# One more slot for the signs, one less for the adjacency tiles, in a graph-attention layer

## The chip, the core and the metric

One core of one Trainium2 chip runs the whole kernel. The metric is device time in microseconds (us) of one execution; the median over the timed runs is what is compared. "Profiled execution" is one further execution recorded by the hardware profiler: all rows below come from it.

## What is computed

One layer of graph attention followed by an MLP, for N = 8192 nodes with 512 features, all in float32:

```python
h = layernorm(x, ln1_g, ln1_b);  Wh = h @ W            # W: 512 x 64
e = f_src[:, None] + f_dst[None, :]                    # two dot products of Wh with a
e = where(e >= 0, e, 0.2 * e)
att = softmax(where(adj > 0, e, -9e15), axis=1)        # adj: 8192 x 8192 int32
x = x + (att @ Wh) @ fc_w.T + fc_b
h2 = layernorm(x, ln2_g, ln2_b)
return x + gelu(h2 @ fc1_w.T + fc1_b) @ fc2_w.T + fc2_b   # hidden width 1024
```

The adjacency matrix (256 MB of int32) has to be read once. The kernel never forms the softmax: exp(leaky(e)) splits into a product of a row factor and a column factor, with one pair of factors for e >= 0 and another for e < 0. So what is needed of each element is a three-valued sign, masked by adj: +0.5 (edge, e >= 0), -0.5 (edge, e < 0) or 0 (no edge). Two matrices of 0 and 1 made from it are multiplied with prepared weights.

## The kernel before

**Blocks and steps.** The rows of the output are done in NB = 16 blocks of BLK = 512 rows (ib = 0 to 15). In a block the 8192 neighbours pass in NQ = 32 steps (q = 0 to 31); a step is PAIR = 2 tiles of 128 neighbours by 512 rows, a [128, 1024] tile. The running number of a step over the whole kernel is k = ib * NQ + q.

**The way of one step.**
1. SyncE (SP) loads the adjacency tile (512 KB) into a ring of RA = 4 slots: `load_adj`, L322 to L326. It first waits until VectorE has masked step k - 4, the slot's last user.
2. VectorE (DVE) `sign(q)`, L699 to L709: two TENSOR_SCALARs (L704) compare a broadcast row of scores with the neighbour's score and write +0.5 or -0.5 in bf16 into a ring of RS = 2 slots. It first waits until ScalarE has read step k - 2.
3. DVE `mask_sign(q)`, L711 to L718: one SCALAR_TENSOR_TENSOR (L716) multiplies the signs with (adj > 0), in place.
4. ScalarE (ACT) makes `mpos` and `mneg` (L523, L524) from the masked sign, in rings of RM = 4 slots.
5. TensorE (PE) `attention(q)`, L887 to L912: four matmuls (L897, L898) for each step, and after every odd step eight more for the denominators (L907).

**Order on VectorE.** DVE's program is written out: `sign(0)`, and then for each q: `mask_sign(q)`, `sign(q + 1)`, and what else stands at this q. The order holds whatever the rings' sizes are.

**The MLP of earlier rows.** While block ib passes, the rows of block ib - 1 get their fc and layernorm and those before them their MLP. Each block has two halves, q = 0 to 15 and q = 16 to 31, and c = q mod 16 is the place in a half. Tables written by hand (`FC1_AT`, `FC2_AT`, `GELU_AT`, `SPLIT_AT`, `X2_AT`, `XN_AT`, `XT_AT` and others) say at which c of which engine a piece of the MLP of 256 rows stands. The pieces named below are:
- PE: `fc1` (L953), `fc2` (L969), fc (L931), the transposes (L942).
- ACT: two GELUs for each hidden tile (L531, L533), `h_hi` (L540).
- GpSimd (POOL): `m_lo` (L446), `rstd` (L441), and the bias added to a loaded x (L436) at c = 6.
- DVE: rows and statistics (L763 to L771) at c = 8 and 11, `normalise` (L776) and `low_half` (L782), and `finish_rows` (L789) at c = 15, which first waits for the last `fc2` of its 256 rows.

POOL runs its program in order: at c = 12 it has two `m_lo` behind the `rstd` of c = 11, and that `rstd` waits for DVE's statistics.

**Order on SyncE.** All transfers go through SP's queue in program order, and SP stands still at each wait. At each q it calls `load_adj(ib, q)` first. With four slots this call passes when DVE has masked step q - 4. At c = 5 of each half it stores finished rows (L377, 512 KB) out of an `x2` buffer, and at c = 6 it waits until that store has landed (L383, shown as L384 in the profile) and then loads the next x into the same buffer (L385, 512 KB). `load_adj` of c = 7 stands behind both. The store and its wait exist from block 2 on (`has_store`). At q = 24 three broadcast loads of 256 KB (L365, L370) follow. In block 0 SP also loads fc1's weights (L349, 2 MB, behind `load_adj(10)`), which DVE needs at L654 after `mask_sign(10)`, and fc2's (L353, 2 MB, behind `load_adj(21)`), after a wait for PE's bias matmuls (L990, the last at q = 17).

Blocks 16 and 17 have no attention: they finish the MLP of the last rows.

Of the kernel before, what the change touches and what calls it, by code (L numbers as in the profile page):

```python
# [7 lines left out]
ALU = mybir.AluOpType  # L8
# [4 lines left out]
BF16 = mybir.dt.bfloat16  # L13
I32 = mybir.dt.int32
# [12 lines left out]
BLK = 512  # L27
# [1 line left out]
TB = BLK // P  # L29
PAIR = 2  # L30
NQ = NT // PAIR
RA = 4
RM = 4
RS = 2
DQ = 2
RX = 4
SUB = 256
# [40 lines left out]
def gat_layer(nc, x, adj_tiles, w, w_t, a, fc_wt, fc_b, ln1_g, ln1_b, ln2_g, ln2_b,  # L78
# [9 lines left out]
    with ctx:  # L88
# [6 lines left out]
        def sem(name):  # L95
            return ctx.enter_context(nc.semaphore(name))
# [40 lines left out]
        def part(start, kib):  # L137
            return arena[:, start * KIB:(start + kib) * KIB]
# [9 lines left out]

        sact = part(24, 2)[0:NT, 0:3 * P].rearrange("p (c n) -> p c n", c=3)

        adj_ring = part(0, 16).bitcast(I32).rearrange("p (r n) -> p r n", r=RA)
        sign_ring = part(16, 4).bitcast(BF16).rearrange("p (r n) -> p r n", r=RS)
        s_bc = part(20, 4).rearrange("p (r n) -> p r n", r=2)
        a_bc = part(24, 2)
        c_bc = part(26, 2)
# [85 lines left out]

        adj_in = [sem(f"adj_in{i}") for i in range(RA)]
        s_in = [sem("s_in0"), sem("s_in1")]
# [4 lines left out]
        signed = sem("signed")  # L248
        masks = sem("masks")
# [53 lines left out]
        def _(sp):  # L303
# [16 lines left out]
                                 ).then_inc(xin_in[par], 16)  # L320

            def load_adj(ib, q):  # L322
                sp.wait_ge(signed, ib * NQ + (q + 1))
                sp.dma_start(adj_ring[:, q % RA, :],
                             adj_tiles[bass.ds(ib, 1), q].rearrange("b p n -> (b p) n")
                             ).then_inc(adj_in[q % RA], 16)  # L326

            for q in range(RA):
                load_adj(0, q)
# [8 lines left out]
            def block_sp(ib, par, attn, steps):  # L338
                first = isinstance(ib, int) and ib == 0
                for q in range(NQ):  # L340
                    half, c = divmod(q, HALF)
                    back, front = steps[half]
                    n = 2 * ib - 3 + half
                    if attn and not (first and q < RA):
                        load_adj(ib, q)
# [108 lines left out]
        def _(act):  # L454

            act.sem_inc(masks, 2 * RS)
            act.sem_inc(wh_sb, 4)
# [42 lines left out]
            def high_weights(p):  # L500

                tiles = slice(p * WT, (p + 1) * WT)
                for c, wdst in enumerate((wpos, wneg)):
                    if p == 0:
                        act.wait_ge(full0_made, c + 1)
                    else:
                        act.wait_ge(full_made, 2 * (p - 1) + c + 1)
                    act.copy(wdst[:, tiles, 0:F], full[c][:, tiles, :]).then_inc(hi_copied, 1)

            def block_act(ib, par, attn, steps):  # L510

                act.activation(warm[:, 1:2], warm[:, 0:1], ACT.Gelu)
                for q in range(NQ):
                    half, c = divmod(q, HALF)
                    back, front = steps[half]
                    n = 2 * ib - 3 + half
                    if isinstance(ib, int) and ib == 0 and q in WEIGHTS_AT:
                        high_weights(WEIGHTS_AT.index(q))
                    if attn:
                        act.wait_ge(signed, ib * NQ + (q + (RA + 1)))  # L520
                        act.wait_ge(masks_free, ib * NQ + (q + 1))
                        src = sign_ring[:, q % RS, :]
                        act.activation(mpos[:, q % RM, :], src, ACT.Relu, scale=2.0).then_inc(masks, 1)  # L523
                        act.activation(mneg[:, q % RM, :], src, ACT.Relu, scale=-2.0).then_inc(masks, 1)  # L524
                    for h in range(HT):
                        if back and c == GELU_AT[h]:
                            act.wait_ge(f_ps, n * HT + (h + 2))
                            act.wait_ge(m_made, n * HT + (h + 1))
                            act.wait_ge(m_free, n * HT + (h + 1))

                            act.activation(gl[:, h % 2, :], ps_f[h % 2][:, 0:SUB], ACT.Gelu,  # L531
                                           bias=fc1_bias[:, h:h + 1])
                            act.activation(m_hi[:, h % 2, :], ps_f[h % 2][:, 0:SUB], ACT.Gelu,  # L533
                                           bias=fc1_bias[:, h:h + 1]).then_inc(gelu_made, 1)
                    for t in range(TS):
                        if front and c == HI_AT[t]:
                            act.wait_ge(xt2, n * TS + (TS + t + 2))
                            if t == 0:
                                act.wait_ge(f_ps, n * HT + (HT + 1))
                            act.copy(h2_hi[:, :, t * P:(t + 1) * P],  # L540
                                     ps_x[:, :].rearrange("p (k n) -> p k n", k=KT)).then_inc(h2hi_made, 1)

            blocks(act, block_act)


        @block.vector
        def _(dve):
# [73 lines left out]
            for i in range(3):  # L621
                for c, ddst in enumerate((den_pos, den_neg)):
                    src = bd[:, c, :] if i == 0 else cols[:, c, :]
# [3 lines left out]
                if i < 2:  # L627
                    for c, ddst in enumerate((den_pos, den_neg)):
                        src = bd[:, c, :] if i == 0 else cols[:, c, :]
# [68 lines left out]

            def sign(ib, par, q):  # L699

                dve.wait_ge(masks, ib * (2 * NQ) + (2 * q + 2))
                for u in range(PAIR):
                    j = PAIR * q + u
                    ins = dve.tensor_scalar(sign_ring[:, q % RS, u * BLK:(u + 1) * BLK], s_bc[:, par, :],  # L704
                                            negd[:, j:j + 1], 0.5, ALU.is_ge, ALU.subtract)
                ins.then_inc(sign_made, 1)
                if q == NQ - 1:
                    dve.wait_ge(sign_made, ib * NQ + NQ)
                    dve.sem_inc(s_free, 1)  # L709

            def mask_sign(ib, q):  # L711

                k = ib * NQ + q
                dve.wait_ge(sign_made, k + 1)
                dve.wait_ge(adj_in[q % RA], ib * (16 * NQ // RA) + 16 * (q // RA + 1))
                dve.scalar_tensor_tensor(out=sign_ring[:, q % RS, :], in0=adj_ring[:, q % RA, :], scalar=0.0,  # L716
                                         in1=sign_ring[:, q % RS, :], op0=ALU.is_gt, op1=ALU.mult
                                         ).then_inc(signed, 1)  # L718

            def epilogue(ib, q):  # L720
# [103 lines left out]
        def _(pe):  # L824
# [33 lines left out]
            for k in range(KT):  # L858
                ins = pe.matmul(ps_wa[:, 2 * k:2 * k + 2], w_rows[:, k * P:(k + 1) * P], a2[:, :],
                                start=True, stop=True)  # L860
# [18 lines left out]
            for t in range(NT):  # L879
                ins = pe.matmul(ps_wh[0][0:F, 0:1], wh_all[:, t, :], ones[:, 0:1], start=(t == 0), stop=(t == NT - 1))  # L880
            ins.then_inc(mean_ps, 1)
            pe.wait_ge(exps_set, 4)
            for c in range(2):
                ins = pe.transpose(ps_misc[0:NT, c * P:(c + 1) * P], ac[:, c, :], ident[:, :])
            ins.then_inc(ac_ps, 1)

            def attention(ib, q):  # L887
                pe.wait_ge(masks, ib * (2 * NQ) + (2 * q + 6))
                if isinstance(ib, int) and ib == 0 and q % (WT // PAIR) == 0:
                    pe.wait_ge(weights_made, q // (WT // PAIR) + 1)  # L890
                if q == 0:
                    pe.wait_ge(attn_ps_free, ib + 1)
                r = q % RM
                for u in range(PAIR):
                    j = PAIR * q + u
                    cut = slice(u * BLK, (u + 1) * BLK)
                    pe.matmul(ps_pos[:, :], wpos[:, j, :], mpos[:, r, cut], start=(j == 0), stop=(j == NT - 1))  # L897
                    pe.matmul(ps_neg[:, :], wneg[:, j, :], mneg[:, r, cut], start=(j == 0), stop=(j == NT - 1))  # L898

                if q % DQ == DQ - 1:  # L900
                    for p in range(q - DQ + 1, q + 1):
                        for c, (m, dw) in enumerate(((mpos, den_pos), (mneg, den_neg))):
                            for u in range(PAIR):
                                j = PAIR * p + u
                                o = 32 * (2 * c + u)
                                half = m[:, p % RM, u * BLK:(u + 1) * BLK].bitcast(BF16)[:, 1::2]
                                ins = pe.matmul(ps_den[o:o + 3, :], dw[:, j, :], half, start=(p == 0),  # L907
                                                stop=(p == NQ - 1), tile_position=(0, o))
                    ins.then_inc(masks_free, DQ)
                if q == NQ - 1:  # L910
                    pe.wait_ge(masks_free, ib * NQ + (NQ + RM))
                    pe.sem_inc(attn_ps, 1)  # L912
# [125 lines left out]
```

## Time and profile before

| | |
|---|---|
| time, median of 3 runs | 1810.69 us (1810.41 to 1811.13) |
| profiled execution, its time | 1811.12 us |
| its span, first to last instruction | 1809.3 us |
| granted TensorE clock, mean | 0.975 |
| busy: PE, DVE, ACT, POOL | 1672.7, 1588.0, 1297.7, 455.9 us |
| DMA | 338.5 MB, mean 187 GB/s |

The profiled execution took 1.8 us beyond its span, and 0.4 us more than the median of the timed runs. Busy shares are means over the whole span and so mix the first 130 us (layernorm and projection), blocks 0 and 1 with little or no MLP, fourteen alike blocks of about 99 us, and a last stretch without attention. Times in rows are from the span's start, and each row starts with a start and a duration unless its group says otherwise.

### The profile page before, as it was taken

The page shows a single profiled execution, that of the slowest core. Times are in us where ns is not written, and L with a number is a line of the kernel's source. Part 1 is how long each engine was busy: PE and PEld are TensorE (multiplying, and loading weights), DVE is VectorE, ACT ScalarE, POOL GpSimd, SP SyncE. Part 2 cuts the span into 40 slices and gives each one's busy share as a digit, 9 for nine tenths or more (in the row PEclk, how much of TensorE's full clock was granted, in tenths as well). Part 3 has the DMA queues.
Part 4 walks back from the last instruction along what each step waited for, and adds up shares of the span by engine and source line. Part 5 has one row for each costly group of instructions (what it writes and reads, how often), then busy time and mean ns, then how long its engine had stood idle before and what let it go on. Part 6 is the DMA issues. An engine that isn't in the chain of part 4 may idle for free.

```text
span 1809.3 us, 28066 instructions
## 1 busy us (share of the span) xinstructions
PE 1672.7 (92%) x10254; PEld 1232.8 (68%) x10286; DVE 1588.0 (88%) x2405; ACT 1297.7 (72%) x1733; POOL 455.9 (25%) x414
## 2 busy tenths in 40 slices
PE   6976679999999999999999999999999999999998
PEld 5873336766776767677667767676776677676777
DVE  7869899999989899999999999999999999989931
ACT  3546578777877777777778777777777787777822
POOL 1130102222223232222212222322232222322222
PEclk9977689999999999999999999999999999999999
DMA  5515666565556656565666556565656555555510
GB/s 201 196 56 199 216 205 215 182 225 186 192 189 193 208 194 215 182 224 178 224 188 199 192 175 213 192 216 182 226 177 226 188 191 192 199 197 198 181 47 24
DMA packets 96105, 338.53 MB, mean 187 GB/s; under 512 B 11747, under 2 KB 12067, under 8 KB 93926
## 3 DMA queue, kind: packets, MB, share of 16 engines
q1 hardware_dynamic: 95974, 336.82, 55.7%
q8 instruction: 78, 1.28, 0.3%
q14 instruction: 53, 0.43, 0.1%
HBM read 319.90 MB, written 16.88 MB: 186 GB/s over the span
## 4 chain that ended last, share of the span: by engine, by line
PE 46%; DVE 34%; issue 11%; POOL 4%; ACT 3%; DMA 1%; SPq 0%; DVEq 0%; ACTq 0%; PEldq 0%; POOLq 0%
PE bank L969 14%; DVE arena L704 13%; DVE arena L716 10%; PE bank L953 8%; PE bank L897 6%; PE bank L898 6%; PE bank L907 4%; PE bank L850 3%; POOL rstd L441 2%; DVE stats L766 2%; POOL m_lo L446 2%; DVE arena L763 2%; PE bank L836 1%; ACT mneg L524 1%; PE bank L942 1%
## 5 line engine op out<-in xcount | busy, mean ns | idle before, releaser
L716 DVE SCALAR_TENSOR_TENSOR arena<-arena 128x1024 bf16<-128x1024 int32 x512 | 690.0, 1348 | 27.7 <-DMA arena<-in_adj_tiles 9.1
L523 ACT ACTIVATE mpos<-arena 128x1024 fp32r<-128x1024 bf16 x512 | 542.6, 1060 | 232.3 <-DVE arena L716 228.1
L524 ACT ACTIVATE mneg<-arena 128x1024 fp32r<-128x1024 bf16 x512 | 536.3, 1048 | 0.0
L704 DVE TENSOR_SCALAR arena<-arena,negd 128x512 bf16<-128x512 f32 x1024 | 512.7, 542 | 22.1 <-ACT mneg L524 19.1
L897 PE MATMUL bank<-mpos,wpos 128*128 128x512 f32 x1024 | 449.1, 439 | 67.0 <-ACT mneg L524 38.5
L446 POOL TENSOR_TENSOR m_lo<-arena,m_hi 128x256 fp32r<-128x256 f32 x256 | 216.1, 849 | 835.7 <-ACT m_hi L533 835.7
L898 PE MATMUL bank<-mneg,wneg 128*128 128x512 f32 x1024 | 411.0, 401 | 0.0
L897 PEld LDWEIGHTS bank<-mpos,wpos 128*128 128x128 f32 x1024 | 197.6, 193 | 158.4 <-ACT mneg L524 76.5
L531 ACT ACTIVATE arena<-bank,fc_bias 128x256 f32<-128x256 f32 x256 | 118.8, 464 | 185.5 <-PE bank L953 140.7
L969 PE MATMUL bank<-fc_hi,m_hi 128*128 128x512 f32 x512 | 224.6, 439 | 27.3 <-POOL m_lo L446 26.3
L898 PEld LDWEIGHTS bank<-mneg,wneg 128*128 128x128 f32 x1024 | 198.9, 194 | 42.7 <-issue 11.1
L969 PE MATMUL bank<-fc_hi,m_lo 128*128 128x512 f32 x512 | 201.4, 393 | 0.0
L969 PE MATMUL bank<-fc_lo,m_hi 128*128 128x512 f32 x512 | 201.2, 393 | 0.0
L953 PEld LDWEIGHTS bank<-h_hi,fc_hi 128*128 128x128 f32 x1024 | 145.1, 189 | 54.7 <-issue 46.5
L953 PE MATMUL bank<-h_hi,fc_hi 128*128 128x256 f32 x1024 | 172.0, 290 | 5.5 <-PE bank L907 4.9
L969 PEld LDWEIGHTS bank<-fc_hi,m_hi 128*128 128x128 f32 x512 | 95.9, 187 | 114.2 <-issue 48.8
L441 POOL TENSOR_TENSOR rstd<-var_eps,minus_half 128x1 f32<-128x1 f32 x64 | 92.1, 1439 | 298.7 <-DVE var_eps L771 298.7
L953 PE MATMUL bank<-h_lo,fc_hi 128*128 128x256 f32 x1024 | 164.3, 283 | 0.0
L953 PE MATMUL bank<-h_hi,fc_lo 128*128 128x256 f32 x1024 | 164.0, 282 | 0.0
L907 PE MATMUL bank<-mneg,den_neg 128*3 128x512 bf16 x1024 | 162.0, 396 | 0.0
L907 PE MATMUL bank<-mpos,den_pos 128*3 128x512 bf16 x1024 | 162.0, 396 | 0.0
L953 PEld LDWEIGHTS bank<-h_lo,fc_hi 128*128 128x128 f32 x1024 | 140.7, 191 | 0.0
(113 smaller groups left out, 1693.6 us busy)
## 6 DMA issues: line engine op xcount, KB each, us to landing
arena<-in_adj_tiles SPq DMA_DIRECT2D x512, 512.0 KB, 3.9
xin<-in_x SPq DMA_DIRECT2D x16, 1024.0 KB, 4.8
arena<-in_x SPq DMA_DIRECT2D x32, 512.0 KB, 4.9
out<-arena SPq DMA_DIRECT2D x32, 512.0 KB, 5.4
arena<-sac_dram SPq DMA_DIRECT2D x49, 256.0 KB, 8.2
arena<-in_fc_wt SPq DMA_DIRECT2D x2, 2048.0 KB, 9.9
fcw<-in_fc_wt SPq DMA_DIRECT2D x2, 128.0 KB, 3.1
arena<-in_fc_b SPq DMA_DIRECT2D x1, 256.0 KB, 4.4
```

Of the source, the lines that this page charges most:

```text
L441: pool.tensor_tensor(rstd[:, t:t + 1], var_eps[:, t:t + 1], minus_half[:, t:t + 1], ALU.pow).then_inc(rstd2, 1)
L446: pool.tensor_tensor(m_lo[:, h % 2, :], gl[:, h % 2, :], m_hi[:, h % 2, :].bitcast(F32), ALU.subtract).then_inc(m_made, 1)
L523: act.activation(mpos[:, q % RM, :], src, ACT.Relu, scale=2.0).then_inc(masks, 1)
L524: act.activation(mneg[:, q % RM, :], src, ACT.Relu, scale=-2.0).then_inc(masks, 1)
L531: act.activation(gl[:, h % 2, :], ps_f[h % 2][:, 0:SUB], ACT.Gelu, bias=fc1_bias[:, h:h + 1])
L704: ins = dve.tensor_scalar(sign_ring[:, q % RS, u * BLK:(u + 1) * BLK], s_bc[:, par, :], negd[:, j:j + 1], 0.5, ALU.is_ge, ALU.subtract)
L716: dve.scalar_tensor_tensor(out=sign_ring[:, q % RS, :], in0=adj_ring[:, q % RA, :], scalar=0.0, in1=sign_ring[:, q % RS, :], op0=ALU.is_gt ...
L897: pe.matmul(ps_pos[:, :], wpos[:, j, :], mpos[:, r, cut], start=(j == 0), stop=(j == NT - 1))
L898: pe.matmul(ps_neg[:, :], wneg[:, j, :], mneg[:, r, cut], start=(j == 0), stop=(j == NT - 1))
L907: ins = pe.matmul(ps_den[o:o + 3, :], dw[:, j, :], half, start=(p == 0), stop=(p == NQ - 1), tile_position=(0, o))
L953: ins = pe.matmul(ps_f[h % 2][:, 0:SUB], wt[:, k, cut], v[:, k, :], start=(i == 0), stop=(i == 3 * KT - 1))
L969: ins = pe.matmul(ps_y[t][:, :], m[:, h % 2, cut], wt[:, h, :], start=False, stop=(h == HT - 1 and i == 2))
```

## The change

The sign ring gets three slots and the adjacency ring three. Three slots of 4 KB and three of 2 KB for each partition take the first 18 KB of the arena where 20 were taken before. 32 steps are not a multiple of three, so slots are counted by the step's running number k instead of by q; the waits on `adj_in` and on `masks` are rewritten in terms of k and RS with the same meaning. In the code before, blocks are already unrolled, so `ib` is a number in each call. No instruction and no transfer is added or removed. What changes in the waits:
- `load_adj(k)` waits for the mask of step k - 3 instead of k - 4.
- `sign(k)` waits for ACT's masks of step k - 3 instead of k - 2.

```diff
-RA = 4
+RA = 3
 RM = 4
-RS = 2
+RS = 3
...
-        adj_ring = part(0, 16).bitcast(I32).rearrange("p (r n) -> p r n", r=RA)
-        sign_ring = part(16, 4).bitcast(BF16).rearrange("p (r n) -> p r n", r=RS)
+        adj_ring = part(0, 12).bitcast(I32).rearrange("p (r n) -> p r n", r=RA)
+        sign_ring = part(12, 6).bitcast(BF16).rearrange("p (r n) -> p r n", r=RS)
...
             def load_adj(ib, q):
-                sp.wait_ge(signed, ib * NQ + (q + 1))
-                sp.dma_start(adj_ring[:, q % RA, :],
-                             adj_tiles[bass.ds(ib, 1), q].rearrange("b p n -> (b p) n")
-                             ).then_inc(adj_in[q % RA], 16)
+                k = ib * NQ + q
+                sp.wait_ge(signed, k + 1)
+                sp.dma_start(adj_ring[:, k % RA, :], adj_tiles[ib, q]).then_inc(adj_in[k % RA], 16)
...
-                        src = sign_ring[:, q % RS, :]
+                        src = sign_ring[:, (ib * NQ + q) % RS, :]
...
-                dve.wait_ge(masks, ib * (2 * NQ) + (2 * q + 2))
+                k = ib * NQ + q
+                dve.wait_ge(masks, 2 * k + 2)
...
-                    ins = dve.tensor_scalar(sign_ring[:, q % RS, u * BLK:(u + 1) * BLK], s_bc[:, par, :],
+                    ins = dve.tensor_scalar(sign_ring[:, k % RS, u * BLK:(u + 1) * BLK], s_bc[:, par, :],
...
-                dve.wait_ge(adj_in[q % RA], ib * (16 * NQ // RA) + 16 * (q // RA + 1))
-                dve.scalar_tensor_tensor(out=sign_ring[:, q % RS, :], in0=adj_ring[:, q % RA, :], scalar=0.0,
-                                         in1=sign_ring[:, q % RS, :], op0=ALU.is_gt, op1=ALU.mult
+                dve.wait_ge(adj_in[k % RA], 16 * (k // RA + 1))
+                dve.scalar_tensor_tensor(out=sign_ring[:, k % RS, :], in0=adj_ring[:, k % RA, :], scalar=0.0,
+                                         in1=sign_ring[:, k % RS, :], op0=ALU.is_gt, op1=ALU.mult
...
-                pe.wait_ge(masks, ib * (2 * NQ) + (2 * q + 6))
+                pe.wait_ge(masks, ib * (2 * NQ) + (2 * q + 2 + 2 * RS))
```

`signed` starts at RA and `masks` at 2 * RS, by the counts added at the start of DVE's and ACT's programs, so `signed >= k + 1` means "step k - RA is masked" and `masks >= 2 * k + 2` means "ACT has read step k - RS".

## Rows read from the trace of the kernel before

**Rows 1.** Busy time, block 3: length, then PE, PEld, DVE, ACT, POOL; clock

```profile
427.00:526.00 99.00, 95.54 (x581) 69.54 (x582) 91.74 (x135) 76.55 (x102) 27.00 (x24) 1.00 0.60 200
```

**Rows 2.** Who waited for whom, whole span: total us, times, longest

```profile
DVE arena L704 <- ACT mneg L524: 19.1, 17, 1.7
DVE arena L716 <- DMA arena<-in_adj_tiles: 9.1, 7, 4.5
SPq L384 <- DMA out<-arena: 91.0, 30, 3.9
```

**Rows 3.** PE and its weight loads in time, block 3, with idle before

```profile
471.18 0.50 PE L969 MATMUL bank<-fc_hi,m_hi 128*128 128x512 f32 x1 [1.72 <-POOL m_lo L446]
...
518.10 0.40 PE L898 MATMUL bank<-mneg,wneg 128*128 128x512 f32 x1
518.54 0.50 PE L969 MATMUL bank<-fc_hi,m_hi 128*128 128x512 f32 x1
```

**Rows 4.** DVE in time, block 3, first half (masks 1, 2 and 7)

```profile
428.56 1.29 DVE L789 TENSOR_TENSOR arena<-bank,arena 128x512 f32<-128x512 f32 x2 [1.41 <-PEq L974]
...
435.24 1.32 DVE L716 SCALAR_TENSOR_TENSOR arena<-arena 128x1024 bf16<-128x1024 int32 x1
...
437.87 1.21 DVE L716 SCALAR_TENSOR_TENSOR arena<-arena 128x1024 bf16<-128x1024 int32 x1
...
451.33 1.22 DVE L716 SCALAR_TENSOR_TENSOR arena<-arena 128x1024 bf16<-128x1024 int32 x1
```

**Rows 5.** DVE in time, block 3, second half (masks 17, 18, 23, 25)

```profile
483.63 1.22 DVE L716 SCALAR_TENSOR_TENSOR arena<-arena 128x1024 bf16<-128x1024 int32 x1
485.80 1.67 DVE L716 SCALAR_TENSOR_TENSOR arena<-arena 128x1024 bf16<-128x1024 int32 x1
...
498.10 1.23 DVE L716 SCALAR_TENSOR_TENSOR arena<-arena 128x1024 bf16<-128x1024 int32 x1 [0.83 <-DMA arena<-in_adj_tiles]
...
506.51 1.23 DVE L716 SCALAR_TENSOR_TENSOR arena<-arena 128x1024 bf16<-128x1024 int32 x1
508.71 0.88 DVE L704 TENSOR_SCALAR arena<-arena,negd 128x512 bf16<-128x512 f32 x2 [0.98 <-ACT mneg L524]
```

**Rows 6.** SP's issues in time, block 3 (x15, x2: merged, start of the first)

```profile
442.94 42.27 SPq L324 DMA_DIRECT2D arena<-in_adj_tiles  x15
...
485.32 0.36 SPq L377 DMA_DIRECT2D out<-arena  x1
...
491.12 1.94 SPq L324 DMA_DIRECT2D arena<-in_adj_tiles  x2
```

**Rows 7.** Adjacency loads, 131 to 1718 us: count, KB each, median us to landing

```profile
arena<-in_adj_tiles SPq DMA_DIRECT2D x508, 512.0 KB, 3.8
```

**Rows 8.** Landing: store, load behind x, second halves, blocks 2, 15; load 7, block 3

```profile
out<-arena SPq DMA_DIRECT2D x1, 512.0 KB, 5.3
arena<-in_adj_tiles SPq DMA_DIRECT2D x1, 512.0 KB, 7.2
...
out<-arena SPq DMA_DIRECT2D x1, 512.0 KB, 5.9
arena<-in_adj_tiles SPq DMA_DIRECT2D x1, 512.0 KB, 4.8
...
arena<-in_adj_tiles SPq DMA_DIRECT2D x1, 512.0 KB, 6.0
```

**Rows 9.** DVE in time, block 0: masks 6 and 7, fc1's weights, mask 22

```profile
153.10 1.23 DVE L716 SCALAR_TENSOR_TENSOR arena<-arena 128x1024 bf16<-128x1024 int32 x1
...
155.15 1.23 DVE L716 SCALAR_TENSOR_TENSOR arena<-arena 128x1024 bf16<-128x1024 int32 x1
...
164.66 2.74 DVE L654 TENSOR_SCALAR fc_hi<-arena,g 128x1024 fp32r<-128x1024 f32 x4 [1.11 <-DMA arena<-in_fc_wt]
...
205.07 1.23 DVE L716 SCALAR_TENSOR_TENSOR arena<-arena 128x1024 bf16<-128x1024 int32 x1 [4.50 <-DMA arena<-in_adj_tiles]
```

**Rows 10.** SP's issue of fc1's weights, block 0

```profile
154.79 0.39 SPq L349 DMA_DIRECT2D arena<-in_fc_wt  x1
```

## The prediction, made before the changed kernel ran

> **What bounds the kernel now.** I read four views. First the busy time by stretch: of the 99.0 us of block 3, PE is busy 95.54 and DVE 91.74 [rows 1]. PE is nearly full, DVE is close behind, so a delay on DVE costs time as soon as PE has to wait for it. Then who waited for whom: the wait that the longer sign ring eases, L704 for ACT, is 19.1 us over the whole span, and the wait that the shorter adjacency ring feeds, L716 for its tile, is 9.1 us, of which 4.5 stand in one place [rows 2]. Third the chain of waits and PE in time, block 3. The chain goes over DVE from `finish_rows` at 428.56 [rows 4] to the statistics of c = 11, over POOL's `rstd` and `m_lo`, and reaches PE at 471.18, where PE had stood still for 1.72 us. It then stays on PE until about 506, passes once more over ACT, DVE and POOL (through the wait at 508.71 [rows 5]), and meets PE at 518.54. There PE had hardly waited: 0.44 us lie between the starts of its last two matmuls, of which 0.40 is the earlier one's own duration [rows 3]. From there PE carries the chain to the next `finish_rows`, which waits for it 1.41 us in block 3 [rows 4]. So a block has two meeting points, one for each half. In the first half DVE is late and anything added to it goes through; in the second the two are level: a delay goes through, a gain does not. Last the issues of SP, because both rings meet there.
>
> **The sign ring, two to three slots.** It adds no work. It can only remove the wait for ACT: 19.1 us in 17 places, about one a block [rows 2]. In block 3 it is the 0.98 us at 508.71 [rows 5]: ACT stood in front of a GELU that waited for PE, and masks and DVE were late behind it. It lies in the second half, where PE gives back no more than the gap at 518.54: at least 0.04 us and at most 0.44, by the two readings of [rows 3]. I take 0.2 for each of 14 blocks as the most that comes back, 3 us, and only where no new wait stands in the way. DVE's order of work is written out, so a third slot lets it run no further ahead than it does, it only forgives a late ACT. In the first half this wait does not occur, so PE's 1.72 us stay. In block 1 there are two such waits, where PE is not held up by DVE. I take nothing for this edit in the sum.
>
> **The adjacency ring, four to three slots: the plain steps.** A tile is now asked for when step k - 3 is masked, and needed when mask k starts. Where DVE does nothing but signs and masks, a step is 2.05 us and a mask 1.23 [rows 9], so the cover is 3 * 2.05 - 1.23 = 4.9 us, where it was 7.0. The median landing is 3.8 us [rows 7]. Most loads stay hidden behind DVE's own work. Not hidden are those behind other transfers.
>
> **The same at the store, second half.** SP stores at c = 5 right after `load_adj(21)`, waits for the store to land, loads x, and only then issues `load_adj(23)`. That wait takes SP 91.0 us in 30 places [rows 2]. In block 3: mask 17 ends at 484.85, the store goes out at 485.32, load 23 at 491.12 [rows 6], and mask 23 starts at 498.10 after 0.83 us of waiting for its tile [rows 5]. Four slots are already one too few there. With three, `load_adj(21)` and with it the store wait for mask 18, whose end is 487.47, that is 2.62 us later [rows 5]. Everything behind moves along: store 487.94, load 23 at 493.74, mask 23 at 500.72. SP is held by a transfer here and not by the ring, which makes it the place where a lost slot counts in full. The sentence of the Trainium skill that bears on it (DMA: Bandwidth & Descriptors, "Anatomy of one DMA") is that a semaphore wait happens on the issuing sequencer before dispatch; by that rule the load behind the wait cannot start early, and the rows of SP agree: 5.80 us from the store to load 23 [rows 6].
>
> What of the 2.62 us reaches the path? From mask 23 to mask 25 DVE took 8.41 us [rows 5]; some 2 us of it are DVE slowed while POOL adds the bias (L436), and this part shrinks when DVE comes later, by a few tenths, so I take 8.1: mask 25 at 508.8. It takes 1.2, so `sign(26)` starts at 510.0 instead of 508.71: 1.3 us late, as half the delay fills the wait for ACT. Block 3 is one of the slow ones: from its store to mask 23 are 12.78 us [rows 5, 6], of which 12.2 are the landings of the store and of load 23. Over the 14 blocks with a store this sum runs from 10.5 to 12.5 with a mean of 11.55; the first (5.3 + 7.2) and the last (5.9 + 4.8) are shown [rows 8]. At the mean the delay is 1.3 - 0.65 = 0.65 us. Times 14: 9 us. Ends: 0, if the new loads land as the fastest do, and 14 * 1.6 = 22, if they land as those of block 2.
>
> **The same, first half.** Mask 1 ends at 436.56 and mask 2 at 439.08 [rows 4], so store, x and load 7 move by 2.52 us. Load 7 went out at 442.94 [rows 6] and landed 6.0 us later [rows 8]; it now goes out at 445.46 and lands at 451.5, against 451.33 when mask 7 wants it [rows 4]. With the landings of the 14 blocks one by one the new wait is 0 to 1.05 us, 0.5 in the mean, and it goes through in full because DVE is the late one here. 14 * 0.5 = 7 us. Ends: 0 and 14 * 1.05 = 15.
>
> **Block 0.** fc1's 2 MB are issued behind `load_adj(10)`, which now waits for mask 7 instead of 6: 155.15 - 153.10 = 2.05 us later [rows 9]. DVE already waited 1.11 us for them, 9.87 us after their issue [rows 9, 10], so all 2.05 reach it, and PE waits for masks in this block. The same edit moves fc2's 2 MB: they wait for mask 18 or for PE's bias matmuls, whichever is later; the two are within 0.2 us of each other. Behind them tile 22 was 4.50 us late [rows 9], and stays so. 2.2 us in all; 1 to 3 as ends. In block 1 there is no store, and its x load waits for nothing: 0.
>
> **Sum.** 9 + 7 + 2.2 = 18 us on the profiled 1811.12 gives 1829.1. The median of the timed runs was 0.43 lower, so 1828.7, rounded to 1829.
>
> **Rivals.**
> 1. *The transfer is hidden anyway.* For it: the median landing of 3.8 us is below the cover of 4.9 [rows 7, 9]. All that is then left is block 0, +2.2, against up to 3 us from the sign ring: 1810.7 + 2.2 - 3 to 1810.7 + 2.2, about 1812. It needs new landings behind the store like the shortest of before, 10.5 us together, in nearly all blocks. Against it: the mean of the 14 blocks is 11.55, and of the 7 waits for tiles [rows 2] six stand in such second halves, with four slots. The Trainium skill says under Best Practices (Trainium Kernel Development and Optimization) to double-buffer so that DMA and compute overlap; by it three slots are one more than needed and this rival is right. The trace agrees for most loads and not for the one behind x.
> 2. *Faster: the wait for ACT comes back.* If DVE's late signs set the second half's pace more than PE's gap shows, because matmuls of PE that look busy are stretched, the 14 blocks give back up to 0.98 each: 14 us, 1797. It decides if DVE's new waits for tiles stay under that 0.98 in most blocks and PE shortens in turn. For it: the chain does run through that wait. Against it: PE's 0.04 to 0.44 us at 518.54 [rows 3].
> 3. *Every pass loses the whole step.* If the landings get longer because loads now go out closer together (load 24 and the three broadcasts follow load 23 within 3 us instead of 4), nothing is absorbed and both halves lose 2.6 and 2.5: 14 * 5.1 + 2.2 = 74 us, 1884. Against it: the same bytes pass, and a fully hidden first half would have to become fully exposed.
> 4. *The change does nothing*, since SP is seldom held by the ring. Against it: the store's issue follows mask 17's end by 0.47 us [rows 5, 6]: it is held by the ring. It is part of rival 1.
>
> **Numbers.** 0.2% of this kernel, 3.6 us, is about what its measurement can tell from no change. My forecast in its width (1815 to 1848: its upper end is the sum of the upper ends, 22 + 15 + 2.2 = 39 us, less 2) 0.74. Rival 1: 0.12, nearly all within 0.2%. Rival 2: 0.06. Rival 3 and what lies between it and the forecast: 0.08. Slower 0.82, within 0.2% 0.11, faster 0.07 (rival 2 and a little of rival 1). The range that holds 8 in 10 takes in the forecast and the upper half of rival 1: 1813 to 1848.
>
> **What would show it.** The wait of L716 for its tile should grow from 9.1 us to some 45 to 70: about 2.5 to 3 in each second half at mask 23, 0 to 1 in each first half at mask 7, both between a store and its x load. SP's issue of the load behind x should follow the same store by 5.8 us as now, but the store should come 2.5 us later in the block. The wait for ACT at `sign(26)` should be gone. PE's wait for `m_lo` should grow to about 2.2 in the first half and to 0.7 to 1.5 in the second, and a block last 100.3 us instead of 99.15. Block 0 should end 2.2 us later. I am wrong if the waits at masks 7 and 23 are there and PE's waits do not grow (a slack of DVE that I did not see), if the landings behind the store differ from those of before, or if other steps wait for tiles, which would say that 4.9 us of cover are too few.

## The result, and the profile after

The changed kernel takes 1842.1 us in the median (1839.94 to 1850.12, 4 runs), beside 1810.55 us for the kernel before. The ratio is 1.0184, 95% interval 1.0153 to 1.0216: slower by 28 to 39 us. 1829 was forecast, in a range of 1813 to 1848. The profiled execution took 1839.94 us, its span is 1838.2 us and its mean granted clock 0.968.

The page of the changed kernel, busy time, the chain that ended last, and one group of instructions (after its count: busy us, mean ns of one, idle us before it, and what ended that idle time; line numbers of ACT, POOL and SP are one lower than before):

```profile
span 1838.2 us, 28066 instructions
PE 1686.7 (92%) x10254; PEld 1243.3 (68%) x10286; DVE 1583.5 (86%) x2405; ACT 1299.8 (71%) x1733; POOL 460.2 (25%) x414
...
DVE 36%; PE 26%; issue 16%; DMA 15%; POOL 4%; SPq 1%; ACT 1%; DVEq 0%; ACTq 0%; PEldq 0%; POOLq 0%
...
L716 DVE SCALAR_TENSOR_TENSOR arena<-arena 128x1024 bf16<-128x1024 int32 x512 | 694.2, 1356 | 73.0 <-DMA arena<-in_adj_tiles 55.7
```

The same third line, the chain that ended last, in the kernel before:

```profile
PE 46%; DVE 34%; issue 11%; POOL 4%; ACT 3%; DMA 1%; SPq 0%; DVEq 0%; ACTq 0%; PEldq 0%; POOLq 0%
```

The instructions are the same in number and DVE even works 4.5 us less. Transfers had 1% of the chain that ended last and now have 15%. Who waited for whom, whole span of the changed kernel (total us, times, longest):

```profile
DVE arena L716 <- DMA arena<-in_adj_tiles: 55.7, 48, 7.1
...
DVE arena L704 <- ACT mneg L523: 1.2, 1, 1.2
...
SPq L383 <- DMA out<-arena: 99.2, 30, 4.3
...
PE bank L969 <- POOL m_lo L445: 44.4, 32, 1.8
```

PE's wait for `m_lo` in the kernel before:

```profile
PE bank L969 <- POOL m_lo L446: 26.3, 19, 1.8
```

Against [rows 2], 17.9 us of waits for ACT went and 46.6 us of waits for tiles came. PE's wait for `m_lo` grew by 18 us, nearly all of it in the second halves (1.31 us each on average, where none was listed before). One second half as an example: block 3, DVE and then SP in time.

```profile
496.80 1.23 DVE L716 SCALAR_TENSOR_TENSOR arena<-arena 128x1024 bf16<-128x1024 int32 x1
...
499.13 1.22 DVE L716 SCALAR_TENSOR_TENSOR arena<-arena 128x1024 bf16<-128x1024 int32 x1 [0.32 <-DMA arena<-in_adj_tiles]
...
502.42 1.23 DVE L716 SCALAR_TENSOR_TENSOR arena<-arena 128x1024 bf16<-128x1024 int32 x1 [1.27 <-DMA arena<-in_adj_tiles]
...
505.73 1.23 DVE L716 SCALAR_TENSOR_TENSOR arena<-arena 128x1024 bf16<-128x1024 int32 x1 [0.81 <-DMA arena<-in_adj_tiles]
...
514.14 1.23 DVE L716 SCALAR_TENSOR_TENSOR arena<-arena 128x1024 bf16<-128x1024 int32 x1
515.29 0.88 DVE L704 TENSOR_SCALAR arena<-arena,negd 128x512 bf16<-128x512 f32 x2
516.20 1.65 DVE L716 SCALAR_TENSOR_TENSOR arena<-arena 128x1024 bf16<-128x1024 int32 x1
...
534.75 1.29 DVE L789 TENSOR_TENSOR arena<-bank,arena 128x512 f32<-128x512 f32 x2 [1.46 <-PEq L974]
```

```profile
493.82 0.36 SPq L376 DMA_DIRECT2D out<-arena  x1
495.99 0.33 SPq L325 DMA_DIRECT2D arena<-in_adj_tiles  x1
500.38 0.33 SPq L384 DMA_DIRECT2D arena<-in_x  x1
500.75 0.91 SPq L325 DMA_DIRECT2D arena<-in_adj_tiles  x2
```

These are masks 20 to 23, then 25, `sign(26)` and mask 26, and the `finish_rows` that ends the half, which began with the one at 486.26. Waits stand at masks 21, 22 and 23; the forecast had only the last of them. SP stores at 493.82, 7.56 us into the half, where it was 4.94 us before ([rows 6] and the start of that half at 480.38): 2.62 us later, as forecast. It then stands until 500.38, and load 23 goes out at 500.75, 6.93 us behind the store, where it was 5.80 in this block before; over the 14 blocks this distance is 6.54 us on average where it was 6.18. Load 23 then lands a little sooner (5.66 us for 5.82), and the landings of the store and of load 23 together take 11.75 us for 11.54. At the end of the chain PE waits, changed kernel, same half:

```profile
525.52 0.51 PE L969 MATMUL bank<-fc_hi,m_hi 128*128 128x512 f32 x1 [1.15 <-POOL m_lo L445]
```

At this place the gap was too small to be listed [rows 3].

**Where the 28.8 us of the profiled executions went.** Cut at the `finish_rows` of DVE (L789), which stand at the end of each half; a length is the difference of two starts.

| stretch | before | after | difference | forecast |
|---|---|---|---|---|
| start to block 2 | 329.19 | 332.24 | +3.05 | +2.2 |
| 14 first halves | 727.29 | 735.68 | +8.39 | +7 |
| 14 second halves | 663.19 | 680.58 | +17.39 | +9 |
| rest, after 1719.67 and 1748.50 | | | 0 | 0 |

The 8.39 us look like the forecast's 7 and are in large part something else. The waits at mask 7 are there, in nine halves and 4.9 us in all. This is the longest, in block 6:

```profile
760.18 1.23 DVE L716 SCALAR_TENSOR_TENSOR arena<-arena 128x1024 bf16<-128x1024 int32 x1 [0.98 <-DMA arena<-in_adj_tiles]
```

Nine first halves lasted 51.66 to 52.54 us, against 51.77 to 51.83 in 13 of 14 before. The other five, four of them with a wait, lasted 53.59 to 53.83. One of them in stretches, changed kernel, first half of block 2 (length, PE, PEld, DVE, ACT, POOL; the number after POOL's is the granted clock):

```profile
371.00:373.00 2.00, 2.00 (x16) 1.78 (x15) 1.77 (x5) 2.00 (x5) 0.39 (x1) 1.00 0.64 246
373.00:375.00 2.00, 0.31 (x2) 0.00 (x0) 2.00 (x5) 1.58 (x3) 2.00 (x2) 1.00 0.27 33
375.00:378.00 3.00, 2.88 (x7) 2.30 (x8) 2.97 (x5) 0.72 (x1) 0.76 (x2) 0.55 0.41 153
378.00:380.00 2.00, 2.00 (x14) 1.00 (x14) 1.99 (x2) 1.99 (x4) 0.91 (x1) 0.82 0.73 260
```

PE stood 1.8 us for `m_lo`, and then ran at 0.5 of its clock, 1.2 GHz, for 3 to 4 us. The kernel before has such a stretch once (the first half of block 9, 53.83 us), the changed one five times, each at the same place, behind the wait for `m_lo`. The one stand before such a stretch in the kernel before is a little longer than its other 13, which are 1.70 to 1.73 us:

```profile
1066.69 0.50 PE L969 MATMUL bank<-fc_hi,m_hi 128*128 128x512 f32 x1 [1.80 <-POOL m_lo L446]
```

Below, a half with such a stretch is called a dropped half.

### The profile page after: what moved, and what is told of

It reads as the page before. It is cut to its first block, busy times and chain, and to the rows that moved or that the text cites. A ratio compares the mean times of both kernels' runs of the same rounds, so it can differ in the third digit from the quotient of the medians.

```text
span 1838.2 us, 28066 instructions
## 1 busy us (share of the span) xinstructions
PE 1686.7 (92%) x10254; PEld 1243.3 (68%) x10286; DVE 1583.5 (86%) x2405; ACT 1299.8 (71%) x1733; POOL 460.2 (25%) x414
## 4 chain that ended last, share of the span: by engine, by line
DVE 36%; PE 26%; issue 16%; DMA 15%; POOL 4%; SPq 1%; ACT 1%; DVEq 0%; ACTq 0%; PEldq 0%; POOLq 0%
DVE arena L704 15%; DVE arena L716 10%; PE bank L969 9%; DMA arena<-in_adj_tiles 8%; DMA out<-arena 6%; PE bank L850 3%; PE bank L897 3%; PE bank L898 3%; PE bank L953 2%; POOL rstd L440 2%; DVE stats L766 2%; DVE arena L763 2%; PE bank L907 2%; POOL m_lo L445 2%; PE bank L836 1%
## 5 line engine op out<-in xcount | busy, mean ns | idle before, releaser
L716 DVE SCALAR_TENSOR_TENSOR arena<-arena 128x1024 bf16<-128x1024 int32 x512 | 694.2, 1356 | 73.0 <-DMA arena<-in_adj_tiles 55.7
L445 POOL TENSOR_TENSOR m_lo<-arena,m_hi 128x256 fp32r<-128x256 f32 x256 | 231.1, 907 | 838.3 <-ACT m_hi L532 838.3
L953 PEld LDWEIGHTS bank<-h_hi,fc_hi 128*128 128x128 f32 x1024 | 144.8, 190 | 55.7 <-issue 46.3
```

Of the source, the lines that this page charges most:

```text
L445: pool.tensor_tensor(m_lo[:, h % 2, :], gl[:, h % 2, :], m_hi[:, h % 2, :].bitcast(F32), ALU.subtract).then_inc(m_made, 1)
L716: dve.scalar_tensor_tensor(out=sign_ring[:, k % RS, :], in0=adj_ring[:, k % RA, :], scalar=0.0, in1=sign_ring[:, k % RS, :], op0=ALU.is_gt ...
L953: ins = pe.matmul(ps_f[h % 2][:, 0:SUB], wt[:, k, cut], v[:, k, :], start=(i == 0), stop=(i == 3 * KT - 1))
```

## The experiments

Ratios are against the kernel before, run on the same chip. The start of the kernel differs from execution to execution whatever the kernel: the first mask of block 0 stands at 130.30 in the profile before, at 130.75 in that of the changed kernel and at 134.30 in another. So I read mechanisms from the lengths of the halves, and times from the medians.

### One ring at a time

The adjacency ring of three alone:

```diff
-RS = 3
+RS = 2
...
-        sign_ring = part(12, 6).bitcast(BF16).rearrange("p (r n) -> p r n", r=RS)
+        sign_ring = part(12, 4).bitcast(BF16).rearrange("p (r n) -> p r n", r=RS)
```

> The changed kernel with its adjacency ring of three and a sign ring of two again. Theory A (the shorter adjacency ring makes the whole loss, at the loads that stand behind the wait for a store; the third sign slot gives nothing): as the changed kernel, 1838 to 1850 us, waits of mask 23 for its tile of about 2.3 us in each second half. Theory B (the longer sign ring itself costs or gives something): off the changed kernel by more than 4 us, below 1835 if it costs, above 1852 if it saves.

Measured: 1845.97 us (1841.58 to 1849.77), ratio 1.0177 (1.0142 to 1.0212). The 14 second halves last 681.62 us together, the changed kernel's 680.58, and mask 23 waits 2.28 us for its tile on average. Theory A holds: the adjacency ring alone makes the loss, and beside it the third sign slot moves nothing that the runs can tell. This kernel too has five first halves of 53.4 to 54.0 us.

The sign ring of three alone, with four adjacency slots (the arena of the changed kernel rearranged; the bias row reads `fcw2`, so fc_b is left out):

```diff
-RA = 3
+RA = 4
...
+        adj_ring = part(0, 16).bitcast(I32).rearrange("p (r n) -> p r n", r=RA)
+        sign_ring = part(16, 6).bitcast(BF16).rearrange("p (r n) -> p r n", r=RS)
+        s_bc = part(22, 4).rearrange("p (r n) -> p r n", r=2)
+        a_bc = part(26, 2)
+        c_bc = part(42, 2)
...
+        fcb_bc = fcw2[:, :]
+        row3 = a_bc[0:3, :]
```

> The kernel before with a sign ring of three and its adjacency ring of four. There is no room for both in the arena: the row of fc_b is left out, the bias addition of GpSimd reads another resident tile of the same shape and type in its place, and two broadcast rows of block 0 are loaded at step 30 and not at 24. Theory A: PE gives back at most 0.04 to 0.44 us for each second half, so 1804 to 1811 us, and the 19 us of waits of the sign for ScalarE go to nearly nothing. Theory B (the wait for ScalarE was on the path in full): 1792 to 1799 us.

Measured: 1805.88 us (1802.51 to 1820.25), ratio 0.9957 (0.993 to 0.9985). Second halves last 47.04 us where they lasted 47.35, first halves 51.73 where they lasted 51.80. No wait of a sign for ACT is left. To see whether the layout did this, the same with `RS = 2` and `part(16, 4)`:

> Control of the run with four adjacency and three sign slots: the same layout, left-out fc_b row and moved loads of block 0, with a sign ring of two. If the third sign slot gave the 0.4%, this is as the kernel before, 1809 to 1812 us, with second halves of 47.35 us. If the layout or the moved loads gave it, it is as that run, 1803 to 1806 us.

Measured: 1815.04 us (1808.29 to 1825.53), ratio 1.0005 (0.9978 to 1.0033), halves of 51.79 and 47.37 us. So the third sign slot, alone, gives 0.4 us a block, 5 us in all and 0.4% by the ratio. The two ratios' intervals just touch (0.9978 and 0.9985), so it is the lengths of the halves that show it. Theory A of the gain holds in kind: it is a small part of the 19 us of waits. A part of what DVE wins is lost again at once: `sign(26)` starts 1.1 us earlier on average, but mask 26 then takes 1.64 us for 1.23, for a reason that the delays below bring out.

### The wait for the store

One line, in the changed kernel and in the kernel before: x is loaded at c = 7, so the adjacency load of c = 7 goes out ahead of the wait.

```diff
-LOAD_AT = 6
+LOAD_AT = 7
```

> The changed kernel with the x load and its wait for the store one place later, behind the adjacency load of c = 7. Theory A (SyncE standing at the store is what makes three slots too few): the waits for tiles at masks 7 and 23 go, the second halves return from 48.6 to about 47.4 us, and the time to 1812 to 1822 us, the rest being block 0 and the clock. Theory C (three slots are too few for the plain landing of 3.7 us plus what other loads add, wherever the store stands): the waits move to masks 8 and 24 or stay, and the time is 1830 us or more.

Measured: 1811.47 us (1806.82 to 1822.24), ratio 0.9997 (0.9972 to 1.0023). This one line takes back the whole loss against the kernel before. Theory A holds for the time; for the place of the waits theory C was partly right, as the rows show. Changed kernel with x at c = 7, waits over the span, and masks 22 to 24 of block 3 with the end of the half:

```profile
DVE arena L716 <- DMA arena<-in_adj_tiles: 28.8, 35, 5.2
```

```profile
499.95 1.22 DVE L716 SCALAR_TENSOR_TENSOR arena<-arena 128x1024 bf16<-128x1024 int32 x1 [0.71 <-DMA arena<-in_adj_tiles]
502.48 1.23 DVE L716 SCALAR_TENSOR_TENSOR arena<-arena 128x1024 bf16<-128x1024 int32 x1
505.84 1.43 DVE L716 SCALAR_TENSOR_TENSOR arena<-arena 128x1024 bf16<-128x1024 int32 x1 [0.81 <-DMA arena<-in_adj_tiles]
...
531.60 1.29 DVE L789 TENSOR_TENSOR arena<-bank,arena 128x512 f32<-128x512 f32 x2 [1.18 <-PEq L974]
```

35 waits of 28.8 us are left, 5.2 of them in one place of block 0. None stands at masks 7 or 23; they are at masks 21 and 22, as in the changed kernel, and at mask 24. So three slots are too few for these tiles, wherever SP waits for the store. But in the second halves they cost little: this half lasts 47.03 us (531.60 from 484.57), less than the 47.37 before, and all 14 together 1.7 us more than with four adjacency slots and the same sign ring (below). With a tile or two late by under a microsecond, as in most of these halves, DVE stays inside the slack of the second half; with the 2.6 us of the store's shift it does not.

The same line in the kernel before:

> The kernel before with the x load one place later. Theory A: with four slots SyncE's stand at the store costs nothing on the path, since ScalarE's wait absorbs it; the waits for tiles of 0.6 to 1.1 us at mask 23 go and the time stays within 2 us of 1810. Theory D (the second half is set by these waits already in the kernel before): 1802 us or less.

Measured: 1809.47 us (1806.59 to 1817.35), ratio 0.9976 (0.9954 to 0.9997). Behind block 0 no mask waits for a tile, and every second half lasts 47.34 to 47.43 us as before. Theory A holds for the blocks. The ratio's interval ends just below 1; the profile shows no second half that got faster, so what the few us come from is not shown.

And with four adjacency and three sign slots:

> Four adjacency and three sign slots (fc_b's row left out as before) and the x load one place later. If the third sign slot's gain is limited by ScalarE and TensorE and not by tiles, blocks stay at 98.8 us and the time at 1803 to 1807 us; if the waits for tiles that were left (0.2 to 1.9 us) cost, it is 2 us or more faster.

Measured: 1802.38 us (1800.93 to 1809.53), ratio 0.9932 (0.9908 to 0.9955): halves of 51.7 and 47.01 us, blocks of 98.7. No tile waits behind block 0. The median is 3.5 us under that with x at c = 6, but the intervals of the ratios overlap and the halves of the two profiles differ by only 1.5 us in all, so whether the tiles' waits cost is not settled. It is the fastest version, but it has no room for fc_b's row in this form. It also tells what the shorter adjacency ring still costs when x is moved and the sign ring is the same: the ratio is 0.9997 with three slots and 0.9932 with four, with intervals apart. That is some 9 us by the medians, of which the two profiles show 4. Of the complete versions, the kernel before with x at c = 7 has the lowest median, 1809.47 us; its interval overlaps that of the changed kernel with x at c = 7.

### A delay of mask 23 and of mask 7 by itself

To price a late DVE without touching a ring or a transfer, I put a reduction of known length ahead of a mask, in the kernel before with x at c = 7. For mask 7 the condition is `q == 7` and 5 tiles (640 elements) are read.

```diff
                 ins.then_inc(sign_made, 1)
+                if ib >= 2 and q == 23:
+                    dve.wait_ge(sign_made, ib * NQ + q + 1)
+                    dve.tensor_reduce(dmax[:, 0:1], wpos[:, 0:20, :].bitcast(F32).rearrange("p t f -> p (t f)"),
+                                      AX_X, ALU.max).then_inc(carrier, 1)
```

> The kernel before with the x load one place later, so that no mask waits for its tile, and in blocks 2 to 15 a maximum over 2560 elements on VectorE (about 2.7 us, its result unused) ahead of mask 23. It gives the delay of mask 23 without any change of a ring or a transfer. Theory F (the forecast's step: VectorE's time from mask 23 to mask 25 shrinks when it comes late, since GpSimd's bias addition stands still): about 8.1 us from mask 23 to 25 and a second half of 47.7 to 47.8 us, 1815 us. Theory G (ScalarE's GELUs stand behind the delayed masks, so GpSimd's bias addition is late too and the slowing comes with it): 8.4 us from mask 23 to mask 25 as in the changed kernel, a second half of 48.3 to 48.7 us and 1823 to 1828 us.

Measured: 1826.46 us (1823.64 to 1835.46), ratio 1.0064 (1.0038 to 1.0089). The second halves last 48.60 us instead of 47.35 and PE waits 1.22 us for `m_lo` at the second meeting point, as in the changed kernel. Block 3 of this kernel, DVE from the added reduction to mask 26, then POOL:

```profile
504.11 2.82 DVE L709 TENSOR_REDUCE dmax<-wpos 128x1 f32<-128x2560 f32 x1
506.85 1.55 DVE L720 SCALAR_TENSOR_TENSOR arena<-arena 128x1024 bf16<-128x1024 int32 x1
...
515.17 1.22 DVE L720 SCALAR_TENSOR_TENSOR arena<-arena 128x1024 bf16<-128x1024 int32 x1
516.32 0.87 DVE L704 TENSOR_SCALAR arena<-arena,negd 128x512 bf16<-128x512 f32 x2
517.23 1.65 DVE L720 SCALAR_TENSOR_TENSOR arena<-arena 128x1024 bf16<-128x1024 int32 x1
```

```profile
507.28 3.72 POOL L436 TENSOR_TENSOR arena<-arena 128x512 f32<-128x512 f32 x2
515.33 1.50 POOL L441 TENSOR_TENSOR rstd<-var_eps,minus_half 128x1 f32<-128x1 f32 x1 [4.33 <-DVE var_eps L775]
516.78 1.02 POOL L446 TENSOR_TENSOR m_lo<-arena,m_hi 128x256 fp32r<-128x256 f32 x1
```

Neither theory was right about the place. From mask 23 to mask 25 are 8.32 us: DVE's slowing by the bias addition shrinks with a delay much as in the forecast, and L436 starts 18.9 us after mask 16 as it does without the delay. The size was Theory G's, and the extra stands two instructions later. POOL's `m_lo` follows `rstd`, which follows DVE. In the kernel before it ran mostly while DVE stood still for ACT (0.98 us, up to 508.71 [rows 5]):

```profile
508.11 0.74 POOL L446 TENSOR_TENSOR m_lo<-arena,m_hi 128x256 fp32r<-128x256 f32 x1
```

Now DVE has no such pause, `m_lo` falls into mask 26, and both take longer: mask 26 1.65 us for 1.23, `m_lo` 1.02 for 0.74. The changed kernel shows the same 1.65 at 516.20 above. So does the kernel with four adjacency and three sign slots, where nothing is late: 1.64 and 1.01 us on average. What the three have in common is that DVE's pause is gone.

The Trainium skill (GPSIMD Engine Reference, "Key points") names the contention: GpSimd shares its SBUF interfaces with VectorE, which shows for DVE instructions with two SBUF inputs, as L716 is, or in a 2-port mode. The trace agrees, by the 0.42 us on mask 26. That this sharing is the cause is not tested by itself; what the runs show is that both instructions take longer in each kernel in which they overlap.

The shorter one, ahead of mask 7:

> The kernel before with the x load one place later, and in blocks 2 to 15 a maximum over 640 elements on VectorE (about 0.7 us, result unused) ahead of mask 7: a delay in the first half with no change of a ring or a transfer. Theory A: the first half passes it on, 51.8 to 52.5 us for each half, 10 us in all, 1819 to 1821 us. Theory H (a longer wait of TensorE for m_lo in the first half also brings on the drops of its granted clock to 1.2 GHz, 5 of 14 first halves in the changed kernel against 1 of 14 before): 3 or more of the 14 first halves at 53.5 us or more, and 1823 to 1828 us. If the drops come by chance: one.

Measured: 1829.29 us (1828.1 to 1830.67), ratio 1.0075 (1.0049 to 1.0102). The delay passes through (theory A): undisturbed first halves last 52.46 us instead of 51.80, with 0.82 us of added work. And six of the 14 last 53.98 to 54.03 us (theory H). The kernel before took 1816.28 us on this chip, so the ratio says more than the median: it makes 13.6 us on 1810.7, or 1824 us, in theory H's range. PE's stand for `m_lo` hardly grew, to 1.78 to 1.80 us in 13 halves where it was 1.73 with x at c = 7 alone; it begins 0.6 us later in the half instead. So theory H is right that the drops come with the delay, but not by a longer wait. One of these in stretches, block 3:

```profile
473.00:475.00 2.00, 1.47 (x6) 1.21 (x7) 2.00 (x3) 1.14 (x2) 1.18 (x2) 0.94 0.79 270
475.00:478.00 3.00, 3.00 (x14) 1.26 (x12) 2.61 (x4) 2.42 (x4) 1.50 (x1) 0.50 0.46 137
478.00:480.00 2.00, 2.00 (x15) 1.70 (x12) 1.62 (x3) 2.00 (x3) 0.25 (x1) 0.96 0.78 258
```

Both together:

> Both delays, ahead of masks 7 and 23. Theory A with H: the sum of the two, 1836 to 1842 us, close to the changed kernel less its loss in block 0, with 3 or more first halves at a dropped clock. Theory A without H: 1835 us or less, one dropped half.

Measured: 1851.87 us (1848.96 to 1855.39), ratio 1.0201 (1.0163 to 1.0239). First halves of 52.46 us or, in ten of 14, of 54.0; second halves of 48.55. It is 10 us above the expectation, by more dropped halves than I had put in and by a chip on which the kernel before took 1816.28. Two delays of DVE on four slots come to the size of the whole change, 1.0201 beside 1.0184, and the second halves match it (679.5 us together, 680.6 in the changed kernel). That the totals agree so well is partly luck: the first halves last 749.9 us together and not 735.7, since all 14 are delayed and ten dropped, and block 0 is not delayed.

### Block 0

```diff
-STAGE1_AT = 10
+STAGE1_AT = 9
-STAGE2_AT = 21
+STAGE2_AT = 20
```

> The changed kernel with the x load one place later and, in block 0, the two loads of MLP weights one step earlier, which sets them where four slots had them. If the shorter ring costs 2 us in block 0 through these two loads, the wait for fc1's weights returns from 2.8 to about 1.1 us and the time is 2 to 3 us under the version without it (1811.5). If block 0's loss is only noise of the start, no difference.

Measured: 1811.87 us (1809.19 to 1821.94), ratio 0.9997 (0.9973 to 1.0021): no difference to the version without it. The wait moved instead of going: fc1's weights are in time, and tile 10, now behind their 2 MB, comes 4.61 us late. So this does not tell what three slots cost in block 0. The rows of the changed kernel tell which waits grew, for one execution: fc1's weights come 3.04 us late for 1.11, tile 22 7.10 for 4.50.

```profile
167.29 2.74 DVE L653 TENSOR_SCALAR fc_hi<-arena,g 128x1024 fp32r<-128x1024 f32 x4 [3.04 <-DMA arena<-in_fc_wt]
...
209.75 1.23 DVE L716 SCALAR_TENSOR_TENSOR arena<-arena 128x1024 bf16<-128x1024 int32 x1 [7.10 <-DMA arena<-in_adj_tiles]
```

## Why the prediction was right, and where its sizes were off

- **Direction, mechanism and main place: right.** SP's stand at the store is what makes three slots lose. Shown by the one line that moves the x load, which brings 1842.1 back to 1811.5, and by the adjacency ring alone, which loses as much as the whole change.
- **Mask 23: right to 0.2 us.** By the forecast it starts on average 18.5 us after mask 16 (500.72 less 0.65 for the mean landings, less the 481.58 of mask 16 in block 3); it starts 18.65 after. `sign(26)` of block 3 was to be 1.3 us late with that block's own long landings, 0.65 with the mean ones; it was 0.7 late in block 3, with shorter landings this time, and 0.87 on average. The forecast had SP issue load 23 5.8 us behind the store, "as now". That was block 3's figure; the average was 6.18 before and is 6.54 after, of which the faster landing of load 23 gives back a part.
- **Mis-sized: what a second half loses, forecast 0.65, measured 1.24 us (9 and 17.4 us in all).** The step "times 14: 9 us" took the delay of `sign(26)` as the delay of PE. Behind `sign(26)` 0.42 us are added, because `m_lo` now runs into mask 26 instead of into DVE's pause. The delayed reduction shows it with no ring changed: 1.25 us a half. The remaining 0.2 us are the mean landing and the time from mask 23 to mask 25, each 0.1 to 0.15 longer than put in.
- **Mis-sized: the first half, forecast 7 us of waits.** There are 4.9 us, in nine halves, 0.18 to 0.98 each, at mask 7 as forecast. They pass through nearly in full: the half with 0.98 lasts 52.54 us, one with none 51.67. PE's wait for `m_lo` was to grow to about 2.2 us and did not: it is 1.61 to 1.81. PE meets `m_lo` up to 0.7 us later in the half instead, so it had taken up DVE's lateness before it got there. About 2 us come off by the third sign slot: without a wait a first half lasts 51.67 us, and 51.80 with the adjacency ring alone changed.
- **Missing: the clock.** Four more dropped halves of 1.5 to 1.9 us each, 6 us in the profiled execution. No term of the sum had it. That they come with a late DVE in the first half is shown by the delay at mask 7 alone: six dropped halves, against none or one in each of the eight kernels, the one before among them, whose first halves are not late. How a late DVE does it is not shown.
- **Block 0: forecast 2.2, measured 3.05** in one execution, start of the kernel included, which by itself was 0.45 later. That leaves 2.6 us from the first mask to block 2, while the profiles of kernels with four adjacency slots differ among themselves by 3.6 us there (197.0 to 200.6). So the term is neither confirmed nor refuted. The wait for fc1's weights grew by 1.9 us, as forecast; tile 22 was to stay 4.50 us late and was 7.10.
- **The sign ring: I took nothing, and in the changed kernel it gives nothing that can be told** (1842.1 with it, 1846.0 without, intervals that overlap). Alone it gives 0.31 us in a second half, inside the 0.04 to 0.44 that PE's gap allowed and above the 0.2 that I took as the most, and 0.1 in a first half, where I had excluded any.
- **Waits for tiles, forecast 45 to 70 us: 55.7, but not all where forecast.** At mask 23 they are 2.3 us a block and not 2.5 to 3. Masks 21 and 22 wait as well, 9.5 us in all behind block 1, which the forecast named as a sign that its cover of 4.9 us is too small. For these tiles it is. It cost little: mask 23 waits for load 23 in any case.
- **The rivals.** Of them, the hidden transfer and the Trainium skill's double-buffering behind it (Trainium Kernel Development and Optimization, "Best Practices") hold for the plain steps. They fail where SP itself stands still. With the x load moved, three adjacency slots are as fast as the kernel before with its four, but only with the third sign slot's gain in them: with equal sign rings, four remain faster (0.9932 against 0.9997).

## What to carry to other kernels

Most of what a lost slot cost here was set by one stand of the queue that issues the ring's loads, so look at what stands ahead of each load in program order, and move that before adding or giving up a slot. Do not add up the waits of an engine: in the second halves of one version here 22 us of waits for tiles cost about 2, and 19 us of waits for ScalarE were worth 5, so price a delay where the engine with slack hands over to the one without. And where a pause goes away, ask whose work ran undisturbed in it.

## What the runs showed of the hardware

TensorE's granted clock fell from 2.4 to 1.2 GHz for 3 to 4 us, in single blocks, directly behind a stand of 1.8 us in a stretch where it was otherwise busy. Over the twelve profiles, 53 of the 168 first halves of blocks 2 to 15 have a stand of 1.78 to 1.81 us for `m_lo`, and 30 of these dropped; in the other 115 the stand is 1.74 us or less, and none dropped. With DVE 0.7 us later ahead of that stand six of 14 dropped, and ten with the second delay too. A dropped half is 1.4 to 1.7 us longer than one that is as late and did not drop. In block 9 it is 1.9 to 2.0 us, but there four kernels have a half 0.3 to 0.5 us longer without a drop. Nearly all of these stands lie between 1.6 and 1.81 us, and the longer ones also begin later in the half, so the length of the stand alone is not shown to be the cause; 23 stands of 1.8 us had no drop behind them. What decides between them stays open. The Trainium skill (TensorE: Matmul & The Clock Gate, Part 1) has the clock follow how busy TensorE has been recently; the runs agree with that direction.
